# Query-key products for the row maxima stacked by two heads in 64 array rows each, and expert weights fetched per tile by SyncE in a two-layer attention and expert kernel

## What was changed

The stack of 72 rows stays for the scores, now in two buffers instead of three and loaded by 13 transfers instead of 7. The products for the maxima use a second copy of q and k, the "pair": 8 of the 9 products of parts, 64 array rows per head, with heads j and j + 2 of a group in rows 0 to 63 and 64 to 127. It has two buffers, each filled by 16 transfers. The products of two such heads are issued one after the other, two units at a time, when both buffers of pS are free. The multiplication by v of the step before moves to right behind the units. The load of all expert weights and VectorE's copies are gone: SyncE reads the tile's expert number and fetches its w1, w2, b2 and small rows with four transfers into a ring of four.

```diff
@@ -45,8 +45,13 @@
     NSTEP = len(STEPS)
     UNITS = []
-    for u in range(8):
-        UNITS += [(u // 2, 1, 4 + 2 * (u % 2)), (u // 2, 1, 5 + 2 * (u % 2)), (2 * (u // 4), 2, u % 4)]
+    WIDE = [(jj, qt) for jj in range(2) for qt in range(4, 8)]
+    NARROW = [(jj, qt) for jj in range(2) for qt in range(4)]
+    for i in range(4):
+        (ja, qa), (jb, qb) = WIDE[2 * i:2 * i + 2]
+        UNITS += [(ja, 1, qa), (2 + ja, 1, qa)]
+        UNITS += [(jj, 2, qt) for jj, qt in NARROW[2 * i:2 * i + 2]]
+        UNITS += [(jb, 1, qb), (2 + jb, 1, qb)]
     NU = len(UNITS)
@@ -65,7 +70,7 @@
     def units_before(n):
-        return min(NG * NU, NU + 5 + 3 * n, AHEAD + 2 * n)
+        return min(NG * NU, NU + 4 + 4 * n, AHEAD + 2 * n)
...
-        q_scr = nc.dram_tensor("q_scr", [B, 3, NG // B, DH, GH * S], bf16, kind="Internal").ap()
-        k_scr = nc.dram_tensor("k_scr", [B, 3, NG // B, DH, GH * S], bf16, kind="Internal").ap()
+        q_scr = nc.dram_tensor("q_scr", [B, 3, NG // B, 2, DH, 2 * S], bf16, kind="Internal").ap()
+        k_scr = nc.dram_tensor("k_scr", [B, 3, NG // B, 2, DH, 2 * S], bf16, kind="Internal").ap()
         m_scr = nc.dram_tensor("m_scr", [NG, 3 * GH * BT, P], bf16, kind="Internal").ap()
         ones_rows = nc.dram_tensor("ones_rows", [3, GH * S], bf16, kind="Internal").ap()
+        small_rows = nc.dram_tensor("small_rows", [E1, P, FC + 2], fp32, kind="Internal").ap()
...
-        mem1 = sb("mem1", [P, E1 * (2 * F1 + D)])
+        mem1 = sb("mem1", [P, 5 * S + NP * D])
...
-        wall = mem1[:, :].rearrange("p (e n) -> p e n", e=E1)
-        w_tile = s_sb[:, :, :].rearrange("p t d -> p (t d)").rearrange("p (a n) -> p a n", a=2)
-        b2_tile = sb("b2_tile", [P, 2, D])
-        s_tile = sb("s_tile", [P, 2, 6])
+        NW = 4
+        w_tile = mem1[:, 0:NW * 2 * F1].rearrange("p (a n) -> p a n", a=NW)
+        b2_tile = mem1[:, NW * 2 * F1:NW * (2 * F1 + D)].rearrange("p (a n) -> p a n", a=NW)
+        s_tile = sb("s_tile", [P, NW, 6])
         latT = w1r_flat[0:2 * LAT, NACC * T:NACC * T + T]
         parts_mem = w2s_flat.bitcast(bf16)
         parts = [parts_mem[:, 3 * T * i:3 * T * i + 3 * T].rearrange("p (a t) -> p a t", a=3) for i in range(2)]
         stack_mem = w1r_flat.bitcast(bf16)
         SM = GH * S
+        PM = 2 * S
+        def pair(side, g):
+            o = (2 * (g % 2) + side) * PM
+            return stack_mem[:, o:o + PM]
         def stack(side, g):
-            o = (2 * (g % 3) + side) * SM
+            o = 4 * PM + (2 * (g % 2) + side) * SM
...
+        def expert_ready(eng, j):
+            eng.wait_ge(s_w1[j % NW], 16 * (NP // RING) + 64 * (j // NW + 1))
         def wait_ffn(eng, m):
             j, sub = (m - 1) // 3, (m - 1) % 3
@@ -317,7 +334,11 @@
         def stack_ready(eng, g):
-            eng.wait_ge(s_stk[g % 3], 16 * 7 * (g // 3 + 1))
+            eng.wait_ge(s_stk[g % 2], 16 * 13 * (g // 2 + 1))
+        def pair_ready(eng, g):
+            eng.wait_ge(s_pair[g % 2], 16 * 16 * (g // 2 + 1))
...
-            def load_experts():
-                w1f = a["L1_ffn_w1"].rearrange("e d f -> d e f")
-                w2f = a["L1_ffn_w2"].rearrange("e (c p) d -> p e c d", p=P)
-                sp.dma_start(wall[:, :, 0:F1], w1f).then_inc(sm["s_wall"], 16)
-                for e in range(E1):
-                    sp.dma_start(wall[:, e, F1:2 * F1].rearrange("p (c d) -> p c d", d=D), w2f[:, e, :, :]).then_inc(sm["s_wall"], 16)
-                sp.dma_start(wall[:, :, 2 * F1:2 * F1 + D], a["L1_ffn_b2"].partition_broadcast(P)).then_inc(sm["s_wall"], 16)
+            def load_expert(j):
+                if j >= NW:
+                    sp.wait_ge(sm["s_fce"], j - NW + 1)
+                e = sp.value_load(tile_e[0:1, j:j + 1], min_val=0, max_val=E1 - 1)
+                done = s_w1[j % NW]
+                sp.dma_start(s_tile[:, j % NW, :],
+                             small_rows[bass.ds(e, 1), :, :].rearrange("a p c -> p (a c)")).then_inc(done, 16)
+                sp.dma_start(w_tile[:, j % NW, 0:F1],
+                             a["L1_ffn_w1"][bass.ds(e, 1), :, :].rearrange("a d f -> d (a f)")).then_inc(done, 16)
+                sp.dma_start(w_tile[:, j % NW, F1:2 * F1].rearrange("p (c d) -> p c d", d=D),
+                             a["L1_ffn_w2"][bass.ds(e, 1), :, :].rearrange("a (c p) d -> p (a c) d", p=P)).then_inc(done, 16)
+                sp.dma_start(b2_tile[:, j % NW, :],
+                             a["L1_ffn_b2"][bass.ds(e, 1), :].to_broadcast([P, D])).then_inc(done, 16)
             def load_stack(g):
                 b, g4 = g // (NG // B), g % (NG // B)
                 sp.wait_ge(sm["s_scr"], 16 * 6 * (b + 1))
-                if g < 2:
-                    sp.wait_ge(sm["s_x1"], 4 * g + 4)
-                if g == 2:
+                if g == 0:
+                    sp.wait_ge(sm["s_x1"], 8)
+                if g == 1:
                     sp.wait_ge(sm["s_vv"], NC)
-                if g >= 3:
-                    sp.wait_ge(sm["s_s1"], GH * NSTEP * (g - 2))
+                if g >= 2:
+                    sp.wait_ge(sm["s_s1"], GH * NSTEP * (g - 1))
                 for x in range(3):
                     rows = slice(3 * DH * x, 3 * DH * x + 3 * DH)
                     for side in range(2):
-                        part = (q_scr[b, x, g4].unsqueeze(1).to_broadcast([DH, 3, GH * S]),
-                                k_scr[b, :, g4].rearrange("y d n -> d y n"))[side]
-                        sp.dma_start(stack(side, g)[rows, :, :].rearrange("p j t -> p (j t)"),
-                                     part).then_inc(s_stk[g % 3], 16)
-                sp.dma_start(stack(1, g)[KQ:KM, :, :].rearrange("p j t -> p (j t)"), ones_rows).then_inc(s_stk[g % 3], 16)
+                        for h in range(2):
+                            part = (q_scr[b, x, g4, h].unsqueeze(1).to_broadcast([DH, 3, 2 * S]),
+                                    k_scr[b, :, g4, h].rearrange("y d n -> d y n"))[side]
+                            sp.dma_start(stack(side, g)[rows, 2 * h:2 * h + 2, :].rearrange("p j t -> p (j t)"),
+                                         part).then_inc(s_stk[g % 2], 16)
+                sp.dma_start(stack(1, g)[KQ:KM, :, :].rearrange("p j t -> p (j t)"), ones_rows).then_inc(s_stk[g % 2], 16)
+            def load_pair(g):
+                b, g4 = g // (NG // B), g % (NG // B)
+                sp.wait_ge(sm["s_scr"], 16 * 6 * (b + 1))
+                if g < 2:
+                    sp.wait_ge(sm["s_x1"], 4)
+                else:
+                    sp.wait_ge(sm["s_um"], NU * (g - 1))
+                for r in range(8):
+                    x, y = r // 3, r % 3
+                    for side in range(2):
+                        part = (q_scr[b, x, g4], k_scr[b, y, g4])[side]
+                        sp.dma_start(pair(side, g)[r:r + 121:8, :],
+                                     part.rearrange("h d n -> (h d) n")).then_inc(s_pair[g % 2], 16)
...
             store_parts(0)
+            load_pair(0)
             load_stack(0)
-            load_experts()
             store_parts(1)
+            load_pair(1)
             load_stack(1)
-            load_stack(2)
             store_m(0)
+            load_pair(2)
+            sp.wait_ge(sm["s_smw"], 3)
+            sp.dma_start(small_rows.rearrange("e p c -> p e c"), smallW[:, :, :]).then_inc(sm["s_smr"], 16)
+            sp.wait_ge(sm["s_te"], 3)
+            sp.wait_ge(sm["s_smr"], 16)
+            for j in range(NW):
+                load_expert(j)
...
-                if n % NSTEP == 0 and n // NSTEP + 2 < NG and n:
-                    load_stack(n // NSTEP + 2)
+                if n % NSTEP == 0 and n // NSTEP + 1 < NG and n:
+                    load_stack(n // NSTEP + 1)
+                if n % NSTEP == 9 and (n + 27) // NSTEP < NG:
+                    load_pair((n + 27) // NSTEP)
...
+                    if j + NW < NSORT:
+                        load_expert(j + NW)
...
+            def product(u, j, at, k0, w):
+                g, qt = u // NU, UNITS[u % NU][2]
+                rows, o = slice(64 * (j // 2), 64 * (j // 2) + 64), (j % 2) * S
+                return nc.tensor.matmul(pS[:, u % 2, at:at + w], pair(0, g)[rows, o + qt * P:o + qt * P + P],
+                                        pair(1, g)[rows, o + k0:o + k0 + w], start=True, stop=True)
+            def pair_free(u):
+                if u % NU == 0:
+                    pair_ready(pe, u // NU)
+                if u == 0:
+                    pe.wait_ge(sm["s_rest"], 4)
             def unit(u):
-                g = u // NU
-                j, heads, qt = UNITS[u % NU]
-                if u % NU == 0:
-                    stack_ready(pe, g)
-                if u == 0:
-                    pe.wait_ge(sm["s_rest"], 4)
+                pair_free(u)
                 if u >= 2:
                     pe.wait_ge(sm["s_um"], u - 1)
+                j, heads, qt = UNITS[u % NU]
                 keys = (qt + 1) * P
```

(109 more changed lines are left out.)

## The computation

```python
# layer 1, attention: x is (B, T, C) = (2, 1024, 128), H = 16, D = 8
kv_latent = jax.nn.gelu(x @ Wkd + bkd, approximate=False)
kv = (kv_latent[..., :L] + kv_latent[..., L:]) @ Wku + bku
k, v = halves of kv, per head;  q = (x @ Wq + bq) per head
attn = jnp.einsum('bqhd,bkhd->bhqk', q, k) / math.sqrt(D)
attn = softmax(where(causal, attn, -inf))
out = einsum('bhqk,bkhd->bqhd', attn, v) @ Wo + bo
# layer 1, experts: 8 of them, D = 128, F = 512
eid = jnp.argmax(x @ centroids.T, axis=-1)
alpha = sigmoid(sum(x * centroids[eid]))
xln = layernorm(x) * ln_g[eid] + ln_b[eid]
ffn = relu(xln @ w1[eid] + b1[eid]) @ w2[eid] + b2[eid]
out = x + alpha * ffn
# join: x + attention * silu(experts)
```

## Where the time went without the edit

| | |
|---|---|
| time, median of 3 runs | 588.66 us (587.24 to 591.12) |
| the profiled execution's own time | 594.74 us |
| its span | 592.9 us |
| TensorE matmul busy | 492.3 us (83%) |
| VectorE busy | 417.2 us (70%) |
| ScalarE busy | 314.1 us (53%) |
| GpSimd busy | 147.0 us (25%) |
| granted clock of TensorE, mean | 0.897 |

### One profiled run, no edit

One profiled execution on the slowest core, in us unless ns is written; L12 is line 12 of the kernel. 1 busy time (PEld: TensorE's weight loads), 2 busy tenths in 40 slices (PEclk: granted clock), 3 DMA queues, 4 the chain that ended last, 5 costly groups with the idle time before them and its releaser, 6 DMA issues. The chain is left out here.

```text
span 592.9 us, 10025 instructions
## 1 busy us (share of the span) xinstructions
PE 492.3 (83%) x3318; PEld 257.0 (43%) x3318; DVE 417.2 (70%) x1196; ACT 314.1 (53%) x624; POOL 147.0 (25%) x175
## 2 busy tenths in 40 slices
PE   3978899899960266856999999999999999999882
PEld 2546677644430122611233545445354454543331
DVE  7579945256640868998769888888878898884135
ACT  2434454465540374351366666766656667666673
POOL 3000005665773000011632012021020120211772
PEclk9989999999985576655679999999999999999996
DMA  4994199598335727940012003012030030000112
GB/s 125 249 136 50 39 283 282 146 275 210 34 32 128 173 108 217 312 141 12 31 46 80 28 14 100 10 41 78 13 91 25 13 101 9 19 10 9 28 40 76
DMA packets 100839, 56.56 MB, mean 95 GB/s; under 512 B 30314, under 2 KB 96132, under 8 KB 99588
## 3 DMA queue, kind: packets, MB, share of 16 engines
q1 hardware_dynamic: 95540, 50.67, 33.9%
q0 software_dynamic: 5248, 5.25, 5.2%
HBM read 40.58 MB, written 15.29 MB: 94 GB/s over the span
## 5 line engine op out<-in xcount | busy, mean ns | idle before, releaser
L1681 ACT ACTIVATE qk_mem<-pT 128x512 f32<-128x512 f32 (+3 forms) x320 | 146.5, 494 | 113.0 <-PE pT L885 109.9
L1377 DVE CUSTOM_DVE_ANT_0 pS<-pS,causal_row 128x640 f32<-128x640 f32 (+7 forms) x256 | 188.9, 780 | 19.0 <-PE pS L863 17.7
L863 PE MATMUL pS<-w1r 72*128 72x512 bf16 (+3 forms) x384 | 103.5, 362 | 7.5 <-DVE negm L1377 7.3
L885 PE MATMUL pT<-w1r 75*128 75x512 bf16 (+3 forms) x320 | 105.6, 344 | 4.7 <-ACT qk_mem L1681 1.8
L568 POOL TENSOR_SCALAR_AFFINE_SELECT qk_mem<-qk_mem 128x512 f32<-128x512 f32 x64 | 42.9, 670 | 217.5 <-ACT qk_mem L1681 192.4
L900 PE MATMUL pM<-qk_mem,xnT 128*32 128x512 f32 (+3 forms) x768 | 84.4, 511 | 7.2 <-DVE w2s L1453 4.1
L885 PEld LDWEIGHTS pT<-w1r 75*128 75x128 bf16 x320 | 33.1, 103 | 56.0 <-ACT qk_mem L1681 36.9
L863 PEld LDWEIGHTS pS<-w1r 72*128 72x128 bf16 x384 | 36.6, 106 | 38.0 <-DVE negm L1377 21.1
L517 POOL DMA_INDIRECT mem<-xn_rows,g_idx x24 | 23.3, 970 | 99.0 <-DVE s_idx L1228 86.2
L530 POOL DMA_INDIRECT acc_rows<-mem,s_idx x24 | 37.2, 1548 | 18.5 <-DVE mem L1267 9.5
L1377 DVE DVE_READ_ACCUMULATOR2_ANT negm<- 128x1 f32 x256 | 36.0, 141 | 0.0
(11 more groups left out here) (281 smaller groups left out, 744.4 us busy)
## 6 DMA issues: line engine op xcount, KB each, us to landing
w1r<-in_L_ffn_W_dram SPq DMA_DIRECT2D x24, 512.0 KB, 5.8
w1r<-q_scr SPq DMA_DIRECT2D x24, 192.0 KB
w1r<-k_scr SPq DMA_DIRECT2D x24, 192.0 KB
acc_rows<-mem SPq DMA_DIRECT2D x4, 1024.0 KB, 9.4
w1r<-acc_rows SPq DMA_DIRECT2D x16, 256.0 KB, 5.1
w2s<-in_L_ffn_W_dram SPq DMA_DIRECT2D x4, 768.0 KB, 13.0
mem<-in_L_ffn_w_dram SPq DMA_DIRECT2D x1, 2048.0 KB, 11.9
mem<-in_L_ffn_w_dram SPq DMA_DIRECT2D x8, 256.0 KB, 6.5
```

Source lines behind the costliest of these rows:

```text
L863: last = nc.tensor.matmul(pS[:, u % 2, at:at + w], stack(0, g)[0:KQ, h, qt * P:qt * P + P], stack(1, g)[0:KQ, h, k0:k0 + w], start=True, s ...
L885: nc.tensor.matmul(bank, stack(1, g)[0:KM, j, kt * P:kt * P + P], stack(0, g)[0:KM, j, q0:q0 + cols], start=True, stop=True).then_inc(sm[" ...
L1377: last = nc.vector.tensor_tensor_reduce(row, row, causal_row[:, S - keys:S], 1.0, -3.0e38, ALU.add, ALU.max, negm[:, j + h, qt:qt + 1])
L1681: nc.scalar.activation(pr1[:, n % 2, j, 0:cols], pT[:, j % 2, 0:cols], ACT.Exp, scale=SC1).then_inc(sm["s_e1"], 1)
```

## Expected

TensorE was taken to bound the loop at full clock. Stacking saves 24 us, half is given back, leaving 13 us, plus 1 or 2 us at most ahead of the loop: 575 us, range 561 to 591 us.

## Measured

The edit cost 1.1% of the run time.

The kernel after takes 595.62 us (median of 17 runs, 592.56 to 602.34), the kernel before on the same chip 589.28 us (17 runs, 586.05 to 597.50). The ratio is 1.0106, 95% interval 1.0077 to 1.0135: about 1% slower, where 575 us had been forecast. The ratios in this document leave out runs that took over 1.5% more than the fastest of their kernel, and are not exactly the quotients of the medians.

What follows compares the result with a forecast made beforehand.

Steps and rivals of the forecast that it cites:

- TensorE bounds the loop of the kernel before, VectorE's copies are off the path: Loop: TensorE busy 38.62 of 40 us at full clock; removing VectorE's copies, 17.4 + 6.3 us, does not shorten the path.
- Two stacked heads stream at the same time: Products for the maxima, 71.3 us of TensorE between 300 and 560 us: half goes, at most 36 us.
- This saves 0.32 us a step: Loop: stacking saves 0.32 us of each 2.9 us step, over some 75 steps 24 us, the rest being pipeline overlap.
- A step falls from 2.9 to 2.73 us, 13 us in all: Loop steps with units: half the saving is given back, so a step takes about 2.73 us, 13 us gained in all.
- Waiting for both buffers opens a gap of 0.5 us for VectorE: Loop: VectorE idles about 0.5 us a step while both buffers of pS are filled, making 2.6 us a step.
- The 2.1 us of work per step: Loop: VectorE's work per step, to which the gap of about 0.5 us was added, giving 2.6 us.
- The earlier multiplication by v delays ScalarE's second half: Loop: the earlier multiplication delays the third score and so ScalarE's second half; part of giving back half, not sized alone.
- a gain of 1 or 2 us ahead of the loop: Ahead of the loop, TensorE at clock 0.50, VectorE busy 8.64 of 10 us: no more than 1 or 2 us.
- SyncE as the strongest way to a loss: SyncE's queue: about 35 us of transfers per group make data late, kernel about 600 us; slower by over 1%: 0.12.
- the 1.84 us: SyncE's queue: time taken for one w2 load, from eight loads in 14.72 us, within about 35 us per group.

## Looking back

### Why the forecast gain did not come

The main cause of the measured 1.06% (6.3 us of the medians): the change puts each step's multiplication by v in front of the third and fourth score, and in the first dozen steps of layer 1's loop, where TensorE still runs at half clock, this lengthens the way to full clock. With the multiplication left at the end of the step in steps 1 to 11 alone, and everything else of the change kept, the kernel took 590.76 us instead of 595.62, and 0.9965 of the kernel before (0.9930 to 1.0000) instead of 1.0106. The two were measured on different chips, where the kernel before itself took 593.95 and 589.28 us: by the medians the multiplication's place in these 11 steps is worth 4.9 us, by the ratios 8.3 us, so most or all of the loss. On one chip, two kernels that both keep the stacking took 599.78 us with the early multiplication in all steps and each unit waiting for its own buffer only, and 588.64 us with it at the end.

This explains why the kernel got slower. It does not explain the whole distance to the forecast, which had the loop gain 13 us: with the multiplication at the end of every step the kernel took 588.64 us, only 4.4 us less than the kernel before on that chip (593.05). The gain of the stacking had been put too high as well. Measured in the profiles, the steady loop gave 4.9 us instead of 13, and the entry, where 1 or 2 us of gain had been expected, cost 5.85 us against the profiled kernel before.

Point by point:

- *TensorE bounds the loop of the kernel before, VectorE's copies are off the path.* Right. The kernel before with the fetches by SyncE and no copies took 0.9957 (0.9902 to 1.0012) of its time, and 12 steps took 39.11 us with and without the copies.
- *Two stacked heads stream at the same time.* Right. The products for the maxima covered 38.7 us of TensorE between 300 and 560 us, after 71.3. The Trainium skill, "TensorEngine Tiling (Array Packing)", section "Tiling Modes", says that different tiles can load weights and multiply in parallel; the trace agrees.
- *This saves 0.32 us a step.* Mis-sized. With the multiplication by v back at the end, so that of the new order only the grouping of the units is left, 12 steps took 37.47 us after 39.11: 0.14 us a step. A term that was missing is the price of going from 75-row scores to 64-row products and back. The kernel before with its products cut from 72 to 64 rows, and no stacking, took 41.54 us per 12 steps, 0.05 us more for each of 48 changes. With the multiplication at the end there are two such changes a step, 0.10 us (an estimate); the remaining 0.08 us was not pinned down. The products themselves lasted as long over 64 rows as over 72 (median 376 and 377 ns). In the kernel after itself the 64-row products are followed by the multiplication by v, which has 128 rows and 32 columns; what that change costs no run measured. The same section of the Trainium skill says that changing the tiling mode drains the engine; the trace agrees, as weight loads that used to be ready in time now wait (none of the 196 weight loads for the maxima waited so between 340 and 500 us before; in the cut kernel they did 68 times, 17.1 us).
- *A step falls from 2.9 to 2.73 us, 13 us in all.* The 2.9 us come out if 96 steps are spread over 290 to 570 us, but the loop's first score is at 275.96 us, and 12 steps in its middle took 39.11 us: a step was 3.26 us long to begin with, and fell to 3.16 us. From VectorE's reciprocal of step 13 to its last one this gave 4.9 us in the profiled pair (256.89 to 251.97 us), not 13.
- *Waiting for both buffers opens a gap of 0.5 us for VectorE.* VectorE did wait longer for the products, 33.0 us between 300 and 560 us after 8.8, but not for this reason. With each unit waiting for its own buffer it waited 32.6 us, and 12 steps took 37.90 us, the same; with the multiplication by v at the end of every step it waited 20.4 us. The 2.1 us of work per step set against it counted the maxima alone: VectorE was busy 31.62 of 40 us, 2.5 us a step.
- *The earlier multiplication by v delays ScalarE's second half.* The mechanism was right, its place was not. In the steady loop it costs 0.43 us per 12 steps (37.90 against 37.47), and TensorE is busy 36.35 of 40 us instead of 38.70. At the entry it costs most: at half clock it takes 1.93 us (1.07 at full), the third score of the second step came 12.9 us behind the first score of the loop instead of 11.0, and full clock stood from about 307 us of the span instead of 291.5 us. Step 13 was reached at 330.00 instead of 320.28 us, and at 323.06 us with the multiplication at the end in steps 1 to 11 only. **This is the step that failed:** the forecast priced the loop at full clock throughout, and for the half-clock stretch it allowed only a gain of 1 or 2 us ahead of the loop. That the entry could cost time stood nowhere in the sum; it cost 5.85 us in the profiled pair.
- *SyncE as the strongest way to a loss.* Not the cause. A w2 fetch took 0.40 us on its queue; the 1.84 us taken for it were from a stretch with the DMA engines full (share 1.07 between 230 and 240 us). But it is not harmless: see below.

The profiled pair differs by only 1.0 us of span, the medians by 6.3. The profiled execution of the kernel before was one of its longer ones (594.74 us, median 589.28): it had full clock from about 287 us and lost it again from 290 to 303 us. The same products in the same order, with only the fetches changed, kept it in their profiled execution and reached step 13 at 318.53 instead of 324.15 us.

The other runs bear this out. Of 32 runs of the kernel before on the two chips of the experiments, the 10 with a mean granted clock of 0.907 to 0.913 took 587.25 to 592.35 us (median 590.4), the 22 with 0.891 to 0.901 took 590.79 to 596.58 us (median 594.7). The kernel with only the fetches changed splits the same way: 5 runs at 0.907 to 0.913 took 585.74 to 589.03 us, 5 at 0.897 to 0.899 took 592.86 to 596.16 us. No run of the kernel after was above 0.899 (592.56 to 602.34 us). So the kernel before sometimes keeps full clock at the entry, the kernel after did so in none of its 17 runs as far as this mean shows, and how often the first does moves its median: 589.28 us in the comparison with the kernel after, 593.05 and 593.95 us on the two other chips. Ratios from different chips carry up to 0.8% of this.

Why the clock came back later is shown only as an association: each kernel whose TensorE order puts more waits or changes of kind into the stretch from 276 us on got it later. It came at about 287 us with the old order, 291.5 or 295 with the multiplication at the end, 307 or 308 with it early, and about 342 and 348.5 in the two kernels with four changes between 75 and 64 rows a step. The Trainium skill, "TensorE: Matmul & The Clock Gate", section "Part 1: The HAM clock gate", says that "the default state is throttled, and activity releases the throttle". The traces agree in that all these kernels start the loop at 0.50 and get full clock while TensorE works; but a full busy share in the profile did not bring it, as the last section shows.

### What to carry to other kernels

Price a new order of work in the stretch where TensorE is at half clock separately: there a matmul in front of a waited-for one costs nearly double (1.93 instead of 1.07 us here), and moving it ahead of two scores came with full clock 12 to 15 us later. When a program has two histories of the clock, look at the granted clock of every run before a difference of 1% is read. Stack small contractions side by side only if products of one row count can be issued in long runs, which no run here tried; here each change between 64-row and 75-row products cost about 0.05 us, and two per step ate a third of the 0.32 us that the stacking should save. When a copy leaves an engine that nobody waits for, expect nothing: 24 us of copies were worth nothing measurable.

### What the hardware showed that was not expected

- Cutting the rows of a matmul from 72 to 64, with nothing else changed, made the kernel 7% slower (631.35 us against 593.95 us): 0.05 us per change of kind in the loop, and half clock until about 348.5 us of the span instead of 303.5.
- TensorE counted as busy through all of 330 to 345 us in that kernel (5.00 of 5 us), at clock 0.50. A full busy share in these rows does not mean that the clock will rise.
- A pause of 2 to 3 us in the loop brought half clock again. With the multiplication at the end in the first steps only, the fifth group waited for its rows of maxima, which go out and back through memory on SyncE's queue, right behind the fetches of a tile's weights:

```profile
431.69 0.28 PE L997 MATMUL pH<-ident,xs_in 128*128 128x128 f32 x1
435.02 1.01 PE L966 MATMUL pT<-w1r 75*128 75x512 bf16 x2 [3.05 <-DMA w1r<-m_scr]
```

```profile
427.00 0.34 SPq L432 DMA_DIRECT2D mem<-in_L_ffn_w_dram  x1
427.44 0.38 SPq L434 DMA_DIRECT2D mem<-in_L_ffn_w_dram  x1
...
428.43 0.42 SPq L490 DMA_DIRECT2D m_scr<-mrows  x1
432.57 0.30 SPq L492 DMA_DIRECT2D w1r<-m_scr  x1
```

  The first fence is TensorE's timeline, the second SyncE's queue. The reload of the rows (w1r<-m_scr) was issued 4.14 us behind their store (m_scr<-mrows); in the kernel before, in the same group, 1.45 us behind it (427.17 and 428.62 us). The clock was 0.50 between 435 and 440 us, and 12 steps took 42.82 instead of 37.90 us. With the multiplication at the end of all steps there were two such pauses of about 2 us, and 12 steps took 40.65 and 40.73 us, so part of the gain of that order is given back there. That the fetches delay the reload is likely from the order of the queue; no run here took them away from it. The profiled execution of the kernel after had no such pause (2.88 us from store to reload in the fifth group).
